# The first pass's W1 product as three single-pass products for graphs 10 to 14

### What does this kernel compute?

```python
def _L0_gnn_ref(features, A, W1, b1, g1, be1, W2, b2, g2, be2):
...
    A_hat = A_norm * dinv[:, None] * dinv[None, :]
    agg = jnp.einsum('nm,bmd->bnd', A_hat, features)
    x = agg.reshape(-1, d)
    h = jax.nn.relu(_batchnorm(x @ W1.T + b1, g1, be1))
    out = h @ W2.T + b2
    out = _batchnorm(out, g2, be2)
    return out.reshape(b, n, -1)
...
h = jnp.maximum(_layernorm(x, axis=-1), 0.0)
x = x + _L0_gnn_ref(h, adj, ...)
```

### What was edited?

The diff adds tiles for the high and low parts of W1 and of the neighbour sum. For graphs 10 to 14, the two f32 products are replaced by six products of the parts (high weights by low sums, low weights by high sums, high by high, for each half of the outputs). ScalarE makes the high part of W1 in its iteration 8 and that of graph b + 1 in its iteration b, behind `normalize(b + 4)`; VectorE makes the low parts, behind `high_part(b + 3)`, and waits for ScalarE's high part before each. Graphs 0 to 9 and 15 keep the f32 products.

```diff
--- before.py
+++ after.py
@@ -85,6 +85,7 @@
 
 
 
+FIRST_SPLIT = 10
 E_BN1, E_BN2, E_LN1, E_LSTM, E_LN2 = (0, 5), (5, 9), (9, 14), (14, 20), (20, 24)
 NORMED = (5,)
 TRACE_SLOTS = {14: (0, 1), 15: (2,), 16: (3,)}
@@ -186,6 +187,10 @@
         with ExitStack() as region:
             XR = sb("XR", [P, GRAPHS - OWN, NT, D], where=region)
             H1 = sb("H1", [P, 2, GRAPHS, NODES], where=region)
+        with ExitStack() as region:
+            w1_halves = sb("w1_halves", [P, 2, 2, P], F32R, where=region)
+            agg_split = sb("agg_split", [P, 2, 2, NODES], F32R, where=region)
+        agg_high, agg_low = ([agg_split[:, part, j, :] for j in range(2)] for part in range(2))
         bias_rows = sb("bias_rows", [RANK1, len(RANK1_ROWS), D], F32R)
         with ExitStack() as region:
             hr = sb("hr", [P, 2, 2, NODES], where=region)
@@ -313,6 +318,7 @@
         hr_ok, y_ok, bn2_stats, yaff_ok = (sem(f"b_{n}") for n in ("hr", "y", "bn2_stats", "yaff"))
         adj_lo = sem("adj_lo")
         mask_ok, rank1_ok = sem("mask_ok"), sem("rank1_ok")
+        first_high, first_low = sem("first_high"), sem("first_low")
 
         own_norm, own_hi, own_lo, own_agg, own_kept, rows_T, x_ok = (
             sem(f"own_{n}") for n in ("norm", "hi", "lo", "agg", "kept", "rows_T", "x"))
@@ -663,6 +669,12 @@
                     for b in range(GRAPHS):
                         if b + 4 < GRAPHS:
                             normalize(b + 4)
+                        if b == FIRST_SPLIT - 2:
+                            act.wait_ge(w_early, 16)
+                            a.activation(w1_halves[:, 0], W[:, BLOCKS["L0_W1"][0]:BLOCKS["L0_W1"][0] + 2, :], ACT.Copy).then_inc(first_high, 1)
+                        if FIRST_SPLIT <= b + 1 < GRAPHS - 1:
+                            act.wait_ge(agg_kept, b + 2)
+                            a.activation(agg_high[(b + 1) % 2], aggS[:, (b + 1) % 2, :], ACT.Copy).then_inc(first_high, 1)
                         if 0 <= b - S_SLOT - 1 < NT:
                             row_bounds(b - S_SLOT - 1)
                         if 0 <= b - PA_SLOT < NT:
@@ -1096,6 +1108,14 @@
                             aggregated(b + 1)
                         if b + 3 < GRAPHS:
                             high_part(b + 3)
+                        if b == FIRST_SPLIT - 2:
+                            dve.wait_ge(first_high, 1)
+                            v.tensor_tensor(w1_halves[:, 1], W[:, BLOCKS["L0_W1"][0]:BLOCKS["L0_W1"][0] + 2, :], w1_halves[:, 0].bitcast(F32),
+                                            ALU.subtract).then_inc(first_low, 1)
+                        if FIRST_SPLIT <= b + 1 < GRAPHS - 1:
+                            dve.wait_ge(first_high, b + 3 - FIRST_SPLIT)
+                            v.tensor_tensor(agg_low[(b + 1) % 2], aggS[:, (b + 1) % 2, :], agg_high[(b + 1) % 2].bitcast(F32),
+                                            ALU.subtract).then_inc(first_low, 1)
                         if b == 0:
                             x_moments(5)
                         if b % 2 == 1 and b // 2 + SINGLES < LN_L1:
@@ -1525,8 +1545,16 @@
                         pe.wait_ge(agg_kept, b + 1)
                         if b >= 2:
                             pe.wait_ge(h_kept, b - 1)
-                        for h in range(2):
-                            last = t.matmul(bank(2 + 2 * (b % 2) + h), w("L0_W1", h), aggS[:, b % 2, :], start=True, stop=True)
+                        if b < FIRST_SPLIT or b == GRAPHS - 1:
+                            for h in range(2):
+                                last = t.matmul(bank(2 + 2 * (b % 2) + h), w("L0_W1", h), aggS[:, b % 2, :], start=True, stop=True)
+                        else:
+                            pe.wait_ge(first_low, b + 2 - FIRST_SPLIT)
+                            for h in range(2):
+                                to = bank(2 + 2 * (b % 2) + h)
+                                t.matmul(to, w1_halves[:, 0, h], agg_low[b % 2], start=True, stop=False)
+                                t.matmul(to, w1_halves[:, 1, h], agg_high[b % 2], start=False, stop=False)
+                                last = t.matmul(to, w1_halves[:, 0, h], agg_high[b % 2], start=False, stop=True)
                         last.then_inc(h_ok, 1)
                         if b + 2 < GRAPHS:
                             aggregate(b + 2)
```

### What did one profiled run look like?

The page is one execution under the profiler, slowest core; times in us unless marked ns, Lnnn a source line. Parts: engine busy times, 40 slices in busy tenths (PEclk is TensorE's granted clock), DMA queues, the critical chain, the costliest instruction groups (busy, mean ns, idle before and its releaser), DMA issues.

```text
span 309.1 us, 4984 instructions; the slowest of 8 cores (307.9 to 309.1 us)
## 1 busy us (share of the span) xinstructions
PE 294.0 (95%) x1651; PEld 216.7 (70%) x1651; DVE 211.6 (68%) x751; ACT 200.5 (65%) x428; POOL 91.0 (29%) x149
## 2 busy tenths in 40 slices
PE   8899999999998999999999999989979998999991
PEld 8886666666664444778568999966768866777781
DVE  0889976986576876761044566796557888899866
ACT  1667776579347887655385666776234289999850
POOL 0558987563100000220000011040022320285561
PEclk9999999999999999999999999999999999999998
DMA  7799900000000000000000000000000048400001
GB/s 191 192 304 293 359 19 1 1 0 2 0 0 0 0 2 2 0 0 2 0 0 0 0 2 1 2 1 0 2 1 0 2 106 199 105 2 2 1 3 68
DMA packets 4393, 14.43 MB, mean 47 GB/s; under 512 B 656, under 2 KB 1168, under 8 KB 3984
## 3 DMA queue, kind: packets, MB, share of 16 engines
q1 hardware_dynamic: 4368, 14.12, 16.2%
HBM read 10.45 MB, written 0.52 MB: 35 GB/s over the span
## 4 chain that ended last, share of the span: by engine, by line
PE 73%; ACT 10%; DVE 10%; DMA 3%; issue 1%; POOL 1%; POOLq 0%; DVEq 0%; ACTq 0%
PE PS L1544 9%; PE PS L1529 9%; PE PS L1604 9%; PE PS L434 8%; PE PS L436 8%; PE PS L435 8%; ACT SM L822 5%; PE PS L1615 4%; ACT PT L834 4%; PE PS L450 3%; PE PS L499 3%; PE PS L442 3%; DMA front<-in_front 3%; DVE ST L360 1%; PE PS L1729 1%
## 5 line engine op out<-in xcount | busy, mean ns | idle before, releaser
L380 POOL TENSOR_TENSOR AFFINE<-VE,MHALF 128x2 f32<-128x2 f32 (+3 forms) x36 | 32.1, 892 | 91.5 <-DVE NMEAN L372 46.3
L434 PE MATMUL PS<-mats,hnL 128*128 128x512 f32 x88 | 41.2, 468 | 2.8 <-DVE hnL L1190 2.6
L436 PE MATMUL PS<-mats,hnH 128*128 128x512 f32 x88 | 34.6, 393 | 0.0
L435 PE MATMUL PS<-mats,hnH 128*128 128x512 f32 x88 | 34.4, 391 | 0.0
L406 ACT ACTIVATE hn<-XR,AFFINE 128x128 f32<-128x128 f32 x56 | 23.1, 484 | 14.9 <-POOL AFFINE L393 14.8
L724 ACT ACTIVATE GA<-PS,GB 128x128 f32<-128x128 f32 (+3 forms) x72 | 25.6, 425 | 7.4 <-PE PS L1615 4.0
L1529 PE MATMUL PS<-aggS,W 128*128 128x512 f32 x64 | 30.0, 593 | 0.0
L499 PE MATMUL PS<-powers 128*128 128x512 f32 x96 | 28.2, 425 | 0.7 <-ACT powers L529 0.7
L1544 PE MATMUL PS<-hr,W 128*128 128x512 f32 x64 | 27.7, 593 | 0.2 <-ACT hr L682 0.2
L682 ACT ACTIVATE hr<-H,AFF 128x512 f32<-128x512 f32 x32 | 24.2, 805 | 3.1 <-PE PS L1544 2.6
L672 ACT ACTIVATE H<-PS,front 128x512 f32<-128x512 f32 x32 | 20.0, 675 | 8.3 <-PE PS L1529 8.3
(11 more groups left out here) (274 smaller groups left out, 628.6 us busy)
## 6 DMA issues: line engine op xcount, KB each, us to landing
XR<-in_x SPq DMA_DIRECT2D x7, 512.0 KB, 12.5
W<-in_blocks SPq DMA_DIRECT2D x1, 3008.0 KB, 26.1
powers<-qk SPq DMA_DIRECT2D x12, 128.0 KB, 2.4
mats<-qk SPq DMA_DIRECT2D x12, 128.0 KB, 2.4
front<-in_front SPq DMA_DIRECT2D x1, 1112.5 KB, 7.8
adjN<-in_adjN SPq DMA_DIRECT2D x1, 1024.0 KB, 10.8
ROW<-in_rows SPq DMA_DIRECT2D x1, 704.0 KB, 18.2
X<-in_x SPq DMA_DIRECT2D x1, 512.0 KB, 8.6
```

What stands on the lines that cost most here:

```text
L380: g.tensor_tensor(ln_of(RSTD, j), ln_of(VE, j), MHALF[:, 0:LN_TILES[j]], ALU.pow).then_inc(ln_rstd, 1)
L434: t.matmul(ps, low[:, m, :], matH[:, m, :], start=start and m == 0, stop=False)
L435: t.matmul(ps, high[:, m, :], matL[:, m, :], start=False, stop=False)
L436: last = t.matmul(ps, high[:, m, :], matH[:, m, :], start=False, stop=stop and m == NT - 1)
```

### How long did it take before?

| quantity | value |
|---|---|
| time, median of 3 runs | 310.93 us |
| time of the profiled execution | 310.93 us |
| its span, slowest core | 309.1 us |
| PE busy | 294.0 us (95%) |
| DVE busy | 211.6 us (68%) |
| ACT busy | 200.5 us (65%) |
| POOL busy | 91.0 us (29%) |
| start of the first W1 product | 23.08 us |
| end of the last W1 product | 89.99 us |

### What did the forecast say?

The prediction took TensorE to bound the first pass. From 310.93 us before, 3.8 us lost at graph 11 and 2.5 at graph 12, less 1.7 saved, added about 4.6 us: 315.5 us, range 312.8 to 318.5.

### What happened to the run time?

Slower: a run takes 1.8% more time than it did.

The kernel now takes 316.42 us (median of 5 runs) beside 310.93 us before; the ratio is 1.0179, with a 95% interval of 1.0167 to 1.0191. It became slower by 5.5 us, although TensorE's work in the first pass became 1.7 us shorter. The profiled execution shown here has a span of 314.2 us on core 7, one of its two slowest, where the stage ran some 0.5 us earlier than in the trace of before (graph 12's normalisation started at 61.57 instead of 62.10).

The account below looks back on a forecast made before the run.

Parts of the forecast that it names:

- TensorE saves 0.34 us for each of five graphs, 1.7 us.: First pass: W1 product falls from 1.72 to 1.38 us, saving 0.34 us of TensorE a graph, 1.7 us in all.
- VectorE stands in iteration 8 for the high part of W1, and the moments of graphs 14 and 15 slip by 3.5 us, to about 68.1 us.: VectorE stands from 61.41 to about 64.1 us behind graph 12's normalisation; moments of graphs 14 and 15 slip from 64.61 to 68.1.
- Graph 14's normalisation slips to about 73.5 us and graph 11's products wait 3.8 us behind it.: Normalisation slips from 69.93 us; graph 11's W1 product starts at 76.4 us, TensorE being free at 72.6: 3.8 us lost.
- The shift and the scaling of the eigenvalue start hold ScalarE up again, and graph 12's product comes some 2.5 us late.: Both now stand behind graph 11's low part and hold ScalarE up; graph 12's product comes some 2.5 us late.
- the upper end of its range: 318.5 us, which allowed for a fall of the granted clock in the new gaps.
- A subtraction takes 0.65 us.: Ahead of graph 11's W1 product: a copy and a subtraction at 0.65 us each, as the 0.71 us scaling.
- With the high parts early enough only the saving remains: 309.2 us.: Should ScalarE's high parts come early enough that VectorE never stands long, only the 1.7 us saving remains: 309.2 us.
- its sum of 3.8 + 2.5 - 1.7, 4.6 us: Wait of graph 11's product plus lateness of graph 12's less TensorE's saving, about 4.6 us, all on the path to the second pass.

### Why the forecast held in its direction and size, and which of its steps did not

The main cause of the 5.5 us is the place of ScalarE's high parts in its in-order queue. They stand behind normalisations that wait for GpSimd, which waits for moments that VectorE computes only after the low parts, which wait for the high parts. With all high parts moved ahead of the normalisations, and nothing else changed, the kernel took 310.26 us instead of 316.42 (310.69 for the kernel before beside it).

- *TensorE saves 0.34 us for each of five graphs, 1.7 us.* Right: undisturbed graphs follow each other in 4.14 us instead of 4.48.
- *VectorE stands in iteration 8 for the high part of W1, and the moments of graphs 14 and 15 slip by 3.5 us, to about 68.1 us.* Right in kind: it stood 2.60 us, and they started at 68.19. But the trace of the changed kernel runs 0.5 us earlier than that of before, so the slip was 4.1 us.
- *Graph 14's normalisation slips to about 73.5 us and graph 11's products wait 3.8 us behind it.* Right in kind: 73.50 us and 3.75 us. That the two figures fit is in part luck: with the 0.5 us put back, both ends of the wait, TensorE free and the low part ready, came some 0.6 us later than forecast. That high parts behind this late normalisation are the costly link was shown by moving only those of graphs 11 to 14: VectorE stood as long for W1 as in the change, yet the kernel took 312.19 us (310.48 for the kernel before beside it). Moving only the high part of W1 left it at 314.56 us, since VectorE then stood 2.35 us for graph 10's high part.
- *The shift and the scaling of the eigenvalue start hold ScalarE up again, and graph 12's product comes some 2.5 us late.* Right in kind, too large, and not the whole. ScalarE stood 2.04 us for the shift. On five of the eight cores graph 12's products then started 5.97 to 5.98 us after graph 11's instead of 4.14, when VectorE's low part was done: some 1.8 us late. On the other three cores, among them the two slowest, the granted clock had stayed at its lower level longer after the gap, and they started 6.58 to 6.84 us after, as TensorE was not yet free when the low part was done. With the gap filled by idle products the clock stayed at 1.00, TensorE waited 1.64 us for that low part, and the kernel took 315.37 us. The clock thus took some 1 us, which the forecast had only as a reason for the upper end of its range.
- *A subtraction takes 0.65 us.* Wrong for two of the five, which took 1.50 and 1.61 us beside 0.69 for the others, while a GpSimd subtraction ran. The first of them ended just before graph 10's products could start, behind 0.47 us of waiting that the forecast did not have; with only W1's high part moved it took 0.69 us, and that wait was gone.
- *With the high parts early enough only the saving remains: 309.2 us.* Not reached. With all of them moved ahead VectorE stood at most 0.80 us for any of them, and the kernel took 310.26 us: a wait of 0.98 us was left ahead of graph 12's products, behind a subtraction of 1.60 us.

So the forecast had the chain of waits right, but its sum of 3.8 + 2.5 - 1.7, 4.6 us, came near the measured 5.5 with some luck, as a term that was too large stood in for two that were missing: on the slowest core 3.75 + 1.8 + 0.9 (clock) + 0.47 - 1.7 is 5.2.

The Trainium skill, "TensorE: Matmul & The Clock Gate", Part 1, names two states of the activity gate, 1.2 and 2.4 GHz; the granted clock agrees, with 0.50 behind the gap (77.6 to 82.0 us on core 7) and 1.00 ahead of it.

### What carries over to other kernels?

Before work is handed from one in-order engine to another and on to a third, write down what stands ahead of it in each queue and what that waits for; here VectorE and ScalarE were 68% and 65% busy before, and twelve small instructions still cost 5.5 us by where they stood. Put a hand-over ahead of any instruction that waits for a slower party, not behind it. A short gap on the engine that bounds a stage can bring a fall of its clock with it, but check whether the clock or the queue behind it sets the next start before paying to keep it up; here keeping it up brought back 1.1 of the 5.5 us.

### What did the runs show of the hardware?

The same subtraction of 128x512 from two SBUF inputs took 0.69 us alone and 1.17 to 1.61 us beside a subtraction of GpSimd's that had started before it. The timeline of POOL in the changed kernel shows who ran beside the 1.50 us one, which started at 66.77:

```profile
66.43 1.29 POOL L890 TENSOR_TENSOR hnL<-hn,hnH 128x512 fp32r<-128x512 f32 x1 [3.73 <-DVE hnH L1002]
```

GpSimd's subtraction ended at 67.72 and VectorE's at 68.27, 0.55 us later, near the 0.69 us that it takes alone: it seems to have begun only when the other had ended. The 1.61 us one at 84.96 stands in the same way to a GpSimd subtraction from 84.72 to 86.02. The kernel with all high parts moved ahead has three more such pairs, with VectorE's end 0.54 to 0.55 us behind GpSimd's, and one the other way round: VectorE's started first (71.46 us, 0.69 us long), and GpSimd's, started at 71.55, took 1.75 us instead of 1.29. Its timeline of POOL:

```profile
71.55 1.75 POOL L890 TENSOR_TENSOR hnL<-hn,hnH 128x512 fp32r<-128x512 f32 x1
75.76 1.29 POOL L890 TENSOR_TENSOR hnL<-hn,hnH 128x512 fp32r<-128x512 f32 x1 [2.46 <-DVE hnH L1002]
```

The Trainium skill, "SBUF — State Buffer", section "SBUF: two separate sides", states that a VectorE instruction with two SBUF inputs and a GpSimd instruction that reads SBUF block each other, and that the one that starts first keeps the shared interface to its end; these rows agree. In that kernel such a collision (VectorE's subtraction from 75.99 took 1.60 us) stands ahead of the one wait that was left, 0.98 us; no run took the collision away, so that the gain would come back without it is argued and not shown.

The clock does not follow from the length of a gap alone. With the parts made but the f32 products kept for all graphs, all eight cores had a gap of 2.03 to 2.05 us ahead of graph 12's product. Five of them, core 0 among them, went on at 1.00, where that product took 1.95 to 1.96 us; on cores 1, 4 and 7 the granted clock fell, to 0.68 to 0.73 between 77.6 and 82.0 us. Core 1's timeline of PE and its busy time in that stretch (start and end; length, then busy of PE, PEld, DVE, ACT and POOL with counts; granted clock; DMA):

```profile
78.25 2.88 PE L1550 MATMUL PS<-aggS,W 128*128 128x512 f32 x4 [2.04 <-ACT H L684]
```

```profile
77.60:82.00 4.40, 3.75 (x7) 2.04 (x8) 2.52 (x6) 4.32 (x9) 1.26 (x1) 0.68 0.01 4
```
